# Queries' cosine from ScalarE's copy for every second item, and two reorderings on VectorE, in a gated local-attention stack

## The chip, the cores and the metric

One Trainium2 chip, eight cores, one program on all of them; each core works on its own half of one of four sequences, and no core talks to another. The metric is the device time of the slowest core in microseconds (us), the median of three runs. Engines are named as in the profile: PE is TensorE (PEld its weight loads), DVE is VectorE, ACT is ScalarE, POOL is GpSimd, SP is SyncE, which only issues DMAs here.

## The reference

The result is `x + s * silu(f)`, with `s` a full attention layer (16 heads of 8) of the normalised input and `f` a stack of six layers of 128 features. The stack is what the change touches, and nearly all of the time. Cut to what matters:

```python
for i in range(6):
    x = attn_layer(shift_tokens(x), Wqkv[i], q_scale[i], k_scale[i], Wo[i]) + x
    x = ffn_layer(shift_tokens(x), ln_g[i], ln_b[i], W1[i], b1[i], W2[i], b2[i]) + x

def attn_layer(x, Wqkv, qs, ksc, Wo):          # 16 heads of 64, windows of 32
    q, k, v = heads(x @ Wqkv)
    q, k = l2norm(q) * qs, l2norm(k) * ksc
    q = q * cos * scale + rotate_half(q) * sin * scale
    k = k * cos / scale + rotate_half(k) * sin / scale
    return merge(local_attention(q, k, v)) @ Wo     # each window sees itself and the one before

def ffn_layer(x, g, bln, W1, b1, W2, b2):
    xn = (x - mean(x)) / sqrt(var(x) + 1e-05) * g + bln
    a, gate = split(xn @ W1 + b1)
    return a * gelu(gate) @ W2 + b2
```

## The kernel before, in words

Everything stays in SBUF, features on the partitions and tokens along the free axis. A core's tokens are 32-token windows, cut into two halves of up to eight windows; a layer's work on one half is a *part* (12 parts: even ones the first half, odd ones the second). A part's attention is done in two *items* of eight heads (four pairs of heads): item `i` is part `i // 2`, group `i % 2`, so **even items are the first group of a part**. There are 24 items. Later layers need fewer windows in the first half, so the even parts shrink.

Each engine runs its own list of steps, waiting on semaphores for the others. The lists are written out by hand in the table `ORDER`: four strings for each engine, and `in_order(i, ...)` runs string `i % 4` for round `i` = -1, 0, 1, ... A round works on several items at once: a step with lag 1 works on item `i + 1`, lag 0 on item `i`, lag -1 on item `i - 1`. So round `i` projects item `i + 1`, and **even items are projected in odd rounds**. Odd rounds also hold the gated feed-forward of a part whose variance was begun in the round before, and its output `xa` is the input of the projections in the same round.

The names in the strings, with the lines of their instructions:

- PE: `Q`, `K`, `V` projections of queries, keys, values (into PSUM `bQ`, `bK`, and `bQ` again: values overwrite the queries), `N` sums of squares, `S` scores, `O` outputs, `Y` output projection, `C` and `A` mean and variance, `H` and `D` up- and down-projection, `U` biases. All have line L377.
- ACT: `q`, `k` scaled copies of queries and keys out of PSUM into SBUF (`qE`, `kE`, L753), `sq`, `sk` squares (L761), `v` values (L718), `E` exponentials (L776), `ce`, `L` squares and inverse root of the variance (L789, L798, L800), `r` roots of the norms, `G`, `g`, `X` gelu with its table loads.
- POOL: `uq`, `uk` sine products of the copies (L1259), `jq`, `jk` joins of cosine and sine part (L1268), `W` outer product of the norms (L1278), `n0`, `n1` normalising of outputs (L1287). In rounds 1, 5, 9, ... `n1` stands between `jq` and `jk`, in rounds 3, 7, 11, ... behind `jk`.
- DVE: `cq`, `ck` cosine products of queries (L982) and keys (L985), `hq`, `hk` shuffles of the sine products (L993), `n` steps of the norms (L1000, L1006, L918, L921, L924, L1012), `w0`, `w1` scores times `W` and their minimum (L1023, L1026), `t` and `T` transposes of probabilities and outputs (L1033, L1053), `s` inverse sums (L1040, L1045), `y` residual (L1068 to L1075), `d` the four steps of the variance (L1082 to L1091), `G0` to `G2` gated blocks (L1108), `z` next input `xa` (L1120 to L1128), `u` biases (L1102).

Before the change the cosine of the queries reads PSUM and scales on the way, and waits for the squares; that of the keys reads ScalarE's copy in SBUF:

```python
v.wait_ge((sq_ok[0], k_ev)[t], i + 1)
if t == 0:
    v.scalar_tensor_tensor(qr[par][:, :, 0:n], bQ..., scale, turn_by, ALU.mult, ALU.mult)
else:
    v.tensor_tensor(kr[g][:, :, W * ka:W * e], kE[:, :, 0:n], turn_by, ALU.mult)
```

Since values overwrite `bQ`, `V` on PE waits for everything that reads the queries there: the copy (`q_ev`), the squares (`sq_ok[0]`) and the cosine (`cos_ok[0]`). Item 0 is projected ahead of the table, beside the first stage (the full attention layer).

Of the kernel before, what the change touches and what calls it, by code (L numbers as in the profile page):

```python
# [16 lines left out]
W = 32  # L17
# [48 lines left out]
         "G g0 g1 g2 X E0 q sq k sk E1 v r k+ sk+ q+ sq+ E0+ E1+",  # L66
         "ce v L r",
         "G g0 g1 g2 X Z E0 q sq k sk E1 v r k+ sk+ q+ sq+ E0+"),
    DVE=("T1 w0 cq w1 y t0 t1 hq hk d d d d n n ck s s T0+ G0+ n n n n",
# [3 lines left out]
    POOL=("n0 n1 uq uk jq jk n0+ W",  # L73
          "uq uk jq n1 jk W n0+",
          "n1 uq uk jq jk W n0+",
# [11 lines left out]
def gated_stack_kernel(nc, x, wq0, wl0, wk0, wv0, vec0, wog0, qkv, wo, par, w1, w2,  # L87
                       rot, mask, const, flag, out):
    f32, bf16 = mybir.dt.float32, mybir.dt.bfloat16
    ALU, ACT, AX = mybir.AluOpType, mybir.ActivationFunctionType, mybir.AxisListType  # L90

    ctx = ExitStack()
    with ctx:
# [35 lines left out]
        kr = [sb(f"kr{g}", [128, GP, NWIN * W]) for g in range(2)]  # L129
        V = [sb(f"V{g}", [128, NWIN, 128]) for g in range(2)]  # L130
        rk_row = [sb(f"rk_row{g}", [128, 2, NWIN + 1, W]) for g in range(2)]
        qr = [sb(f"qr{k}", [128, GP, MAXT]) for k in range(2)]
        temps = sb("temps", [128, 10, GP * MAXT])
        qE, kE, uq, uk, sqq, sqk = (temps[:, n].rearrange("p (k t) -> p k t", k=GP) for n in range(6))
# [103 lines left out]
        def need(eng, s, n):  # L238

            if n > 0:  # L240
                eng.wait_ge(s, n)
# [133 lines left out]
        def _(pe):  # L375
# [50 lines left out]
            def value(i, half):  # L426
                part, g, _, ka, _, e = place(i)
                pe.wait_ge(q_ev, i + 1)
                pe.wait_ge(sq_ok[0], i + 1)
                pe.wait_ge(cos_ok[0], i + 1)  # L430
                for w in halves(ka, e, half):
                    for pp in range(2):
                        for hh in range(2):
                            r = 64 * pp + 32 * hh
                            o = mm(bQ[r:r + 32, 128 * (w - ka):128 * (w - ka) + 128].rearrange("p (k c) -> p k c", k=2),
                                   xa[:, W * w:W * w + W], slab[:, part // 2 % 2, GP * g + pp:GP * g + GP:2, 2, 64 * hh:64 * hh + 64])
                if half:
                    o.then_inc(v_mm, 1)
# [277 lines left out]
        def _(act):  # L716
# [29 lines left out]
            def project(i, t):  # L746
                part, _, _, ka, _, e = place(i)
                n, src = (e - ka) * W, (bQ, bK)[t].rearrange("p (k t) -> p k t", k=GP)
                act.wait_ge((q_mm, k_mm)[t], i + 1)
                if t:  # L750
                    need(act, cos_ok[t], i)
                need(act, u_ok[t], i)
                act.activation((qE, kE)[t][:, :, 0:n], src[:, :, 0:n], ACT.Identity,  # L753
                               scale=scale(part // 2, t)).then_inc((q_ev, k_ev)[t], 1)
# [125 lines left out]
        def _(v):  # L880
# [93 lines left out]
            def cosine(i, t):  # L974
                part, g, par, ka, _, e = place(i)
                n = (e - ka) * W
                v.wait_ge((sq_ok[0], k_ev)[t], i + 1)
                need(v, s_mm, 2 * i - 2)
                turn_by = rot_sb[:, 2 * t:2 * t + 1, W * ka:W * e].broadcast_to([128, GP, n])
                if t == 0:  # L980
                    scale = par_all[:, NPAR * (part // 2):NPAR * (part // 2) + 1]
                    v.scalar_tensor_tensor(qr[par][:, :, 0:n], bQ.rearrange("p (k t) -> p k t", k=GP)[:, :, 0:n], scale, turn_by,  # L982
                                           ALU.mult, ALU.mult).then_inc(cos_ok[t], 1)
                else:
                    v.tensor_tensor(kr[g][:, :, W * ka:W * e], kE[:, :, 0:n], turn_by, ALU.mult).then_inc(cos_ok[t], 1)  # L985

            SWAP = [(i + 16) % 32 for i in range(32)]

# [416 lines left out]
```

## Time and profile before

| | us |
|---|---|
| median of 3 runs (488.02 to 488.2) | 488.18 |
| the profiled execution | 488.58 |
| span of its slowest core, which the profile shows | 486.8 |
| spans of all cores in it | 480.4 to 486.8 |
| busy on that core: PE / DVE / ACT / POOL | 415.1 / 352.3 / 272.0 / 254.0 |

The 1.8 us between the execution and its span lie around the span. Start times are counted from the start of the span. No engine is busy all the time: the work of a round passes from engine to engine, and the busy shares (85, 72, 56 and 52%) are means over stretches that wait for different engines. A row of the timeline gives the start, the duration, the engine, the line, what is written and read, the shape, and in brackets how long the engine had been idle before it and which engine ended that.

### The profile page before, as it was taken

How to read it: one execution, taken by the hardware profiler on the slowest of the kernel's cores; microseconds unless marked ns; L12 is line 12 of the kernel's file. 1: busy time of each engine (PE TensorE's matmuls, PEld its weight loads, DVE VectorE, ACT ScalarE, POOL GpSimd, SP SyncE). 2: the span in 40 equal slices, each digit the busy share in tenths (PEclk: the TensorE clock that was granted, in tenths of full speed). 3: DMA queues.
4: the chain of work that ended last, by engine and by line, in shares of the span. 5: the costliest groups of instructions: out<-in, count | busy, mean ns of one | idle time of the engine just before them, and what ended most of it. 6: DMA issues, size and time to landing. Idle time of an engine off the chain costs nothing.

```text
span 486.8 us, 20948 instructions; the slowest of 8 cores (480.4 to 486.8 us)
## 1 busy us (share of the span) xinstructions
PE 415.1 (85%) x8903; PEld 319.2 (66%) x8903; DVE 352.3 (72%) x870; ACT 272.0 (56%) x824; POOL 254.0 (52%) x183
## 2 busy tenths in 40 slices
PE   2786897887998989998989979889798897889885
PEld 1464322666876868877777768777677776777663
DVE  5549764485896994896878968779776787767843
ACT  3130357636557656657566675566745566475533
POOL 6353001455855854855738657377562766447520
PEclk9978589997999997999999999999999999999999
DMA  6763000011111111111111121111211112000000
GB/s 143 213 122 109 2 1 3 18 36 30 42 42 52 35 36 34 36 40 54 51 35 36 36 75 51 36 35 36 73 53 34 36 36 76 17 3 3 3 4 12
DMA packets 20268, 21.74 MB, mean 45 GB/s; under 512 B 2033, under 2 KB 18720, under 8 KB 20128
## 3 DMA queue, kind: packets, MB, share of 16 engines
q1 hardware_dynamic: 19960, 19.74, 14.6%
q8 instruction: 71, 1.16, 1.0%
q10 hardware_dynamic: 216, 0.66, 0.7%
q14 instruction: 21, 0.17, 0.1%
HBM read 18.67 MB, written 0.52 MB: 39 GB/s over the span
## 4 chain that ended last, share of the span: by engine, by line
PE 38%; DVE 26%; issue 14%; ACT 11%; POOL 7%; DMA 1%; ACTq 1%; SPq 0%; DVEq 0%; POOLq 0%
PE PS L377 38%; ACT temps L776 7%; POOL weights L1278 4%; DVE temps L993 3%; DVE qr L982 2%; POOL kr L1268 2%; DVE mx L1211 2%; ACT temps L761 2%; DVE root_t L918 2%; DVE temps L1033 2%; DVE temps L1023 2%; DVE kr L985 1%; DVE low L1026 1%; POOL qr L1268 1%; DVE ss_t L1000 1%
## 5 line engine op out<-in xcount | busy, mean ns | idle before, releaser
L1259 POOL TENSOR_TENSOR temps<-temps,rot_sb 128x768 f32<-128x768 f32 (+5 forms) x48 | 83.3, 1754 | 65.3 <-ACT temps L753 65.3
L776 ACT ACTIVATE temps<-temps,low 128x64 f32<-128x64 f32 x256 | 85.8, 340 | 39.9 <-DVE low L1026 39.8
L377 PE MATMUL PS<-xa,slab 128*128 128x192 f32 (+5 forms) x384 | 75.3, 348 | 6.2 <-DVE xa L1060 3.1
L377 PE MATMUL PS<-V,temps 32*32 32x64 f32 x4064 | 70.9, 216 | 5.8 <-DVE temps L1033 3.6
L377 PEld LDWEIGHTS PS<-V,temps 32*32 32x32 f32 x4064 | 60.0, 105 | 20.9 <-issue 11.5
L753 ACT ACTIVATE temps<-PS,par_all 128x768 f32<-128x768 f32 (+5 forms) x48 | 42.0, 874 | 56.4 <-PE PS L377 53.7
L377 PEld LDWEIGHTS PS<-xa,slab 128*128 128x128 f32 x384 | 64.5, 202 | 12.0 <-issue 8.6
L1268 POOL TENSOR_TENSOR kr<-kr,temps 128x768 f32<-128x768 f32 (+5 forms) x24 | 41.8, 1743 | 43.1 <-DVE kr L985 35.9
L1268 POOL TENSOR_TENSOR qr<-qr,temps 128x768 f32<-128x768 f32 (+5 forms) x24 | 42.9, 1788 | 26.9 <-DVE temps L993 26.8
L377 PE MATMUL PS<-slab,xa 128*32 128x128 f32 x1104 | 36.8, 283 | 16.7 <-DVE qr L982 16.7
L776 ACT ACTIVATION_READ_ACCUMULATOR temps<-temps,low 128x1 f32 x256 | 49.0, 191 | 0.0
L1278 POOL TENSOR_TENSOR weights<-rk_row,rn 128x768 f32<-128x768 f32 (+4 forms) x24 | 31.9, 1331 | 30.6 <-DVE rk_row L1012 30.6
L993 DVE STREAM_SHUFFLE temps<-temps 128x768 f32<-128x768 f32 (+5 forms) x48 | 46.9, 1001 | 0.0
L1287 POOL TENSOR_TENSOR oT<-oT,rd_row 128x384 f32<-128x384 f32 (+4 forms) x48 | 43.1, 908 | 5.8 <-DVE rd_row L1045 5.5
L982 DVE SCALAR_TENSOR_TENSOR qr<-PS,par_all,rot_sb 128x768 f32<-128x768 f32 (+5 forms) x24 | 23.5, 980 | 29.8 <-ACT temps L761 29.8
L377 PEld LDWEIGHTS PS<-slab,xa 128*32 128x32 f32 x1104 | 30.5, 113 | 20.8 <-issue 20.5
L377 PE MATMUL PS<-kr,qr 64*32 64x64 f32 (+1 forms) x2048 | 40.2, 225 | 0.7 <-POOL kr L1268 0.7
L377 PE MATMUL PS<-temps,const_sb 128*64 128x192 f32 (+5 forms) x384 | 38.8, 336 | 0.0
L761 ACT ACTIVATE temps<-PS 128x768 f32<-128x768 f32 (+5 forms) x48 | 37.4, 779 | 1.8 <-issue 1.8
L377 PEld LDWEIGHTS PS<-kr,qr 64*32 64x32 f32 x2048 | 32.3, 111 | 8.6 <-issue 6.8
L1023 DVE TENSOR_TENSOR temps<-PS,weights 128x384 f32<-128x384 f32 (+4 forms) x48 | 24.4, 509 | 18.3 <-POOL weights L1278 10.5
L377 PE MATMUL PS<-xc,w_sb 128*128 128x192 f32 (+9 forms) x144 | 29.6, 329 | 9.3 <-DVE xc L1091 7.0
(124 smaller groups left out, 701.3 us busy)
## 6 DMA issues: line engine op xcount, KB each, us to landing
slab<-qkv SPq DMA_DIRECT2D x40, 192.0 KB, 2.4
wo_sb<-wo SPq DMA_DIRECT2D x10, 256.0 KB, 2.9
w_sb<-w SPq DMA_DIRECT2D x6, 341.0 KB
slab<-qkv SPq DMA_DIRECT2D x1, 1536.0 KB, 11.6
rot_sb<-rot SPq DMA_DIRECT2D x1, 896.0 KB, 13.3
w_sb<-w SPq DMA_DIRECT2D x6, 128.0 KB
kst<-kst SPq DMA_DIRECT2D x2, 288.0 KB
wo_sb<-wo SPq DMA_DIRECT2D x1, 512.0 KB, 4.1
```

The lines of the kernel that those rows point to most:

```text
L377: return pe.matmul(o, l, r, start=start, stop=stop, **k)
L753: act.activation((qE, kE)[t][:, :, 0:n], src[:, :, 0:n], ACT.Identity, scale=scale(part // 2, t)).then_inc((q_ev, k_ev)[t], 1)
L761: act.activation((sqq, sqk)[t][:, :, 0:n], src[:, :, 0:n], ACT.Square).then_inc(sq_ok[t], 1)
L776: n = act.activation(seg, seg, ACT.Exp, bias=low[:, par, p, w:w + 1], scale=-1.0, accum_out=psums[:, par, p, w:w + 1])
L918: v.tensor_tensor(t, a, r, ALU.mult).then_inc(s, 1)
L982: v.scalar_tensor_tensor(qr[par][:, :, 0:n], bQ.rearrange("p (k t) -> p k t", k=GP)[:, :, 0:n], scale, turn_by, ALU.mult, ALU.mult).then_i ...
L993: v.stream_shuffle(a, a, SWAP).then_inc(sh_ok[t], 1)
L1023: v.tensor_tensor(mine, bank(4 + p)[:, 0:64 * nq].rearrange("p (w c) -> p w c", c=64), weights[:, p, 0:nq, :], ALU.mult).then_inc(x_ok, 1)
L1259: pool.tensor_tensor((uq, uk)[t][:, :, 0:n], (qE, kE)[t][:, :, 0:n], rot_sb[:, 2 * t + 1:2 * t + 2, W * ka:W * e].broadcast_to([128, GP, n ...
L1268: pool.tensor_tensor(r, r, (uq, uk)[t][:, :, 0:n], ALU.add).then_inc(r_ok[t], 1)
L1278: pool.tensor_tensor(weights[:, :, 0:nq, :], rows, rn[:, par, 0:2, qa - ka:e - ka].unsqueeze(3).broadcast_to([128, 2, nq, 2 * W]), ALU.mul ...
L1287: pool.tensor_tensor(a, a, rd_row[:, par, p, 0:nq].rearrange("p w c -> p (w c)").unsqueeze(1).broadcast_to([128, 2, W * nq]), ALU.mult).th ...
```

## The change

Three things. For even items the queries' cosine on DVE reads ScalarE's copy `qE` and waits for that copy; `V` on PE then no longer waits for the cosine, and the copy of a later item waits, in turn, for the cosine that reads it. In even rounds `hk` goes behind the variance's four steps `d` and two steps `n` of the norms. In odd rounds `G2` goes ahead of the transpose `T1`.

```diff
-    DVE=("T1 w0 cq w1 y t0 t1 hq hk d d d d n n ck s s T0+ G0+ n n n n",
-         "G1 T1 G2 w0 z w1 cq t0 u hq n n hk ck t1 T0+ n n n n s s",
-         "T1 w0 cq w1 y t0 t1 hq hk d d d d n n ck s s T0+ G0+ n n n n",
-         "G1 T1 G2 w0 z w1 cq t0 hq n n hk ck t1 T0+ n n n n s s"),
+    DVE=("T1 w0 cq w1 y t0 t1 hq d d d d n n hk ck s s T0+ G0+ n n n n",
+         "G1 G2 T1 w0 z w1 cq t0 u hq n n hk ck t1 T0+ n n n n s s",
+         "T1 w0 cq w1 y t0 t1 hq d d d d n n hk ck s s T0+ G0+ n n n n",
+         "G1 G2 T1 w0 z w1 cq t0 hq n n hk ck t1 T0+ n n n n s s"),
...
                 pe.wait_ge(sq_ok[0], i + 1)
-                pe.wait_ge(cos_ok[0], i + 1)
+                if i % 2:
+                    pe.wait_ge(cos_ok[0], i + 1)
...
                 act.wait_ge((q_mm, k_mm)[t], i + 1)
-                if t:
-                    need(act, cos_ok[t], i)
+                need(act, cos_ok[t], i)
...
-                v.wait_ge((sq_ok[0], k_ev)[t], i + 1)
+                v.wait_ge(k_ev if t else sq_ok[0] if i % 2 else q_ev, i + 1)
...
-                if t == 0:
+                if t == 0 and i % 2:
...
-                    v.tensor_tensor(kr[g][:, :, W * ka:W * e], kE[:, :, 0:n], turn_by, ALU.mult).then_inc(cos_ok[t], 1)
+                    dst = kr[g][:, :, W * ka:W * e] if t else qr[par][:, :, 0:n]
+                    v.tensor_tensor(dst, (qE, kE)[t][:, :, 0:n], turn_by, ALU.mult).then_inc(cos_ok[t], 1)
```

TensorE's order stays as it is; what moves is a wait. The difference at the keys, values and norms of an even item (values are the rows `PS<-slab,xa`, keys stand ahead, norms behind; in brackets the semaphores):

```order
 L377 MATMUL PS<-xa,slab 128x224 [waits xa_hi,ss_tr,xa_lo,ld_qkv1]
 L377 MATMUL PS<-xa,slab 128x224
-L377 MATMUL PS<-slab,xa 32x128 [waits cos_ok0,sq_ok0,q_ev]
+L377 MATMUL PS<-slab,xa 32x128 [waits sq_ok0,q_ev]
 L377 MATMUL PS<-slab,xa 32x128 x15
-L377 MATMUL PS<-slab,xa 32x128 [waits cos_ok0,sq_ok0,q_ev]
+L377 MATMUL PS<-slab,xa 32x128 [waits sq_ok0,q_ev]
 L377 MATMUL PS<-slab,xa 32x128 x11
 L377 MATMUL PS<-temps,const_sb 64x224 [waits sq_ok1,sq_ok0,k_ev]
```

The values of an even item now wait for ScalarE alone; those of odd items wait as before.

VectorE in an even round, from the transposes `t0`, `t1` to the keys' cosine, before (L993 stands for `hq` and `hk`, L1082 to L1091 for `d`, L1000 and L1006 for the first two `n`, L985 for `ck`):

```order
L1033 STREAM_TRANSPOSE temps<-temps 128x384 x2
L993 STREAM_SHUFFLE temps<-temps 128x4x192 x2
L1082 SCALAR_TENSOR_TENSOR PS<-PS,rstd 128x192
L1085 SCALAR_TENSOR_TENSOR xc<-PS,par_all,rstd 128x192
L1088 SCALAR_TENSOR_TENSOR PS<-PS,rstd 128x192
L1091 SCALAR_TENSOR_TENSOR xc<-PS,xc 128x192
L1000 STREAM_TRANSPOSE ss_t<-PS 128x192
L1006 TENSOR_SCALAR root_a<-ss_t 128x4x6
L985 TENSOR_TENSOR kr<-temps,rot_sb 128x4x192
```

and with the change, whose lines on VectorE are one later:

```order
L1034 STREAM_TRANSPOSE temps<-temps 128x384 x2
L994 STREAM_SHUFFLE temps<-temps 128x4x192
L1083 SCALAR_TENSOR_TENSOR PS<-PS,rstd 128x192
L1086 SCALAR_TENSOR_TENSOR xc<-PS,par_all,rstd 128x192
L1089 SCALAR_TENSOR_TENSOR PS<-PS,rstd 128x192
L1092 SCALAR_TENSOR_TENSOR xc<-PS,xc 128x192
L1001 STREAM_TRANSPOSE ss_t<-PS 128x192
L1007 TENSOR_SCALAR root_a<-ss_t 128x4x6
L994 STREAM_SHUFFLE temps<-temps 128x4x192
L986 TENSOR_TENSOR kr<-temps,rot_sb 128x4x192
```

One of the two shuffles now stands behind six instructions that it stood ahead of.

VectorE at the start of an odd round, from `G1` to the queries' cosine, before (`G1`, `G2` are L1108, `T1` is L1053, `z` L1120 to L1128):

```order
L1108 SCALAR_TENSOR_TENSOR hid<-PS,hbias,hid 128x192
L1053 STREAM_TRANSPOSE oT<-PS 128x384
L1108 SCALAR_TENSOR_TENSOR hid<-PS,hbias,hid 85x192
L1023 TENSOR_TENSOR temps<-PS,weights 128x384
L1026 TENSOR_REDUCE low<-temps 128x6
L1120 SCALAR_TENSOR_TENSOR xa<-PS,par_all,xT 64x192
...
L982 SCALAR_TENSOR_TENSOR qr<-PS,par_all,rot_sb 128x4x192
```

and with the change:

```order
L1109 SCALAR_TENSOR_TENSOR hid<-PS,hbias,hid 128x192
L1109 SCALAR_TENSOR_TENSOR hid<-PS,hbias,hid 85x192
L1054 STREAM_TRANSPOSE oT<-PS 128x384
L1024 TENSOR_TENSOR temps<-PS,weights 128x384
L1027 TENSOR_REDUCE low<-temps 128x6
L1121 SCALAR_TENSOR_TENSOR xa<-PS,par_all,xT 64x192
...
L986 TENSOR_TENSOR qr<-temps,rot_sb 128x4x192
```

The two gated blocks now stand side by side, and the queries' cosine has become a product of two operands in SBUF (`temps` holds the copy, `rot_sb` the cosines).

## Rows read from the trace of the kernel before

**Rows 1.** The page's first line.

```profile
span 486.8 us, 20948 instructions; the slowest of 8 cores (480.4 to 486.8 us)
```

**Rows 2.** The chain of waits over the whole span: start, duration, what ran.

```profile
25.47 1.29 DVE qr L982
26.90 9.66 PE PS L377 x93
...
256.67 2.99 PE PS L377 x64
...
265.18 1.49 POOL weights L1278
```

**Rows 3.** Waits: who waited for whom, us in total, times, the longest.

```profile
POOL kr L1268 <- DVE kr L985: 35.9, 23, 2.2
...
DVE qr L982 <- ACT temps L761: 29.8, 12, 5.5
...
DVE temps L1023 <- POOL weights L1278: 10.5, 16, 1.3
```

**Rows 4.** Timeline of an odd round (round 9, with `n1` ahead of `jk`).

```profile
253.87 0.90 ACT L753 ACTIVATE temps<-PS,par_all 128x768 f32<-128x768 f32 x1 [1.18 <-PE PS L377]
254.67 0.80 ACT L761 ACTIVATE temps<-PS 128x768 f32<-128x768 f32 x1
254.85 3.60 POOL L1259 TENSOR_TENSOR temps<-temps,rot_sb 128x768 f32<-128x768 f32 x2 [5.08 <-ACT temps L753]
...
255.51 1.02 DVE L982 SCALAR_TENSOR_TENSOR qr<-PS,par_all,rot_sb 128x768 f32<-128x768 f32 x1 [2.29 <-ACT temps L761]
...
258.40 1.82 POOL L1268 TENSOR_TENSOR qr<-qr,temps 128x768 f32<-128x768 f32 x1
...
260.18 0.87 POOL L1287 TENSOR_TENSOR oT<-oT,rd_row 128x320 f32<-128x320 f32 x1
...
261.12 0.94 DVE L985 TENSOR_TENSOR kr<-temps,rot_sb 128x768 f32<-128x768 f32 x1
...
262.13 1.81 POOL L1268 TENSOR_TENSOR kr<-kr,temps 128x768 f32<-128x768 f32 x1 [1.09 <-DVE kr L985]
...
262.80 1.18 DVE L918 TENSOR_TENSOR root_t<-root_a,rn 128x24 f32<-128x24 f32 x1
```

**Rows 5.** Timeline of the first stage, item 0.

```profile
26.41 2.37 POOL L1259 TENSOR_TENSOR temps<-temps,rot_sb 128x1024 f32<-128x1024 f32 x1 [1.45 <-ACT temps L753]
...
27.92 1.94 DVE L985 TENSOR_TENSOR kr<-temps,rot_sb 128x1024 f32<-128x1024 f32 x1
28.73 3.35 POOL L1268 TENSOR_TENSOR qr<-qr,temps 128x1024 f32<-128x1024 f32 x1
```

**Rows 6.** Timelines of POOL and of DVE in round 0, item 1.

```profile
102.09 2.35 POOL L1268 TENSOR_TENSOR qr<-qr,temps 128x1024 f32<-128x1024 f32 x1 [3.37 <-DVE temps L993]
...
103.57 0.92 DVE L1006 TENSOR_SCALAR root_a<-ss_t 128x32 f32<-128x32 f32 x1
```

**Rows 7.** Timeline of an odd round without `n1` ahead of `jk` (round 11).

```profile
289.48 1.53 POOL L1268 TENSOR_TENSOR qr<-qr,temps 128x640 f32<-128x640 f32 x1
...
291.87 0.81 DVE L985 TENSOR_TENSOR kr<-temps,rot_sb 128x640 f32<-128x640 f32 x1
```

**Rows 8.** Timeline of an even round (round 8): shuffles, variance, first gated block.

```profile
239.87 1.03 DVE L993 STREAM_SHUFFLE temps<-temps 128x768 f32<-128x768 f32 x1
...
241.67 0.36 ACT L800 ACTIVATE rstd<-rstd 128x192 f32<-128x192 f32 x1
...
242.06 0.37 DVE L1082 SCALAR_TENSOR_TENSOR PS<-PS,rstd 128x192 f32<-128x192 f32 x1 [0.21 <-ACT rstd L800]
...
244.86 1.82 POOL L1268 TENSOR_TENSOR kr<-kr,temps 128x768 f32<-128x768 f32 x1 [2.00 <-DVE kr L985]
...
246.20 0.42 DVE L1108 SCALAR_TENSOR_TENSOR hid<-PS,hbias,hid 128x192 f32<-128x192 f32 x1 [0.29 <-ACT hid L826]
```

**Rows 9.** Groups of instructions by line: count, busy us, mean ns of one, idle before.

```profile
L1053 DVE STREAM_TRANSPOSE oT<-PS 128x384 f32<-128x384 f32 (+4 forms) x48 | 24.3, 507 | 2.1 <-PE PS L377 2.0
```

## The prediction

> **What bounds it.** The page's first line comes first: eight cores run the same program in 480.4 to 486.8 us and the slowest counts [rows 1]. TensorE is the busiest engine, but the chain of waits is a relay, so each term below is read at its place in the chain. Two links of the chain are what the change is about: the queries' cosine on VectorE, behind ScalarE's squares and ahead of TensorE's values (25.47, 26.90; 256.67), and GpSimd's outer product W, at 265.18 [rows 2]. The waits say how often: VectorE's cosine L982 waits 29.8 us in 12 places for the squares, and the scores' weighing L1023 waits 16 times for W, 10.5 us; GpSimd's last join waits 23 times for the keys' cosine, 35.9 us [rows 3]. The reader is to see how one odd round runs [rows 4]: ScalarE's copy q ends at 254.77, GpSimd's sine starts at 254.85, the squares end at 255.47, the cosine runs 255.51 to 256.53, the values start at 256.67. GpSimd then works without a gap to 261.05, and waits 1.09 us for the keys' cosine (261.12 to 262.06) before the join at 262.13. The small step L918 at 262.80 takes 1.18 us and ends 0.04 after that join does.
>
> I call a pass through the order table a round; round i projects item i+1.
>
> **Part 1, the values without the cosine.** In the odd rounds the values would start 0.14 us behind the squares, not behind the cosine: 255.61 for 256.67, 1.06 sooner. Whether that reaches the end hangs on Part 2. At item 0 it does: the values at 26.90 head 9.66 us of unbroken TensorE work [rows 2], the cosine of 1.29 goes from between, and nothing there waits for VectorE's shuffle: 26.90 less about 25.5, **-1.4**. Its bounds are 0 (a transfer of the first stage ends that run) and -1.4.
>
> **Part 2, the cosine from the copy.** It now multiplies two operands in SBUF, as the keys' cosine does (0.94 us against 1.02 from PSUM [rows 4]), and can start at 254.81, as VectorE follows ScalarE by 0.04 and GpSimd by 0.08. That puts it 0.04 ahead of GpSimd's sine, a multiply of SBUF too. No row shows this pair; the nearest are in the first stage [rows 5]. There the keys' cosine, issued at 27.92 under GpSimd's sine (26.41 to 28.78), took 1.94 us and ended 1.1 after the sine, and GpSimd's next join took 3.35 us, against 2.35 for the same size [rows 6]. So the two exclude each other, and each way costs the whole of the other's time. L918 is another such wait [rows 4]; the cosine from PSUM beside the sine is not (1.02 us).
>
> The Trainium skill ("SBUF — State Buffer", Who interferes with whom) states it as a lock: a VectorE instruction with two SBUF inputs and a GpSimd instruction that reads SBUF exclude each other for the whole instruction, and whoever issues first keeps it. The rows agree; by that rule the lead of 0.04 us gives the sum below, whereas every long wait of VectorE in these rows has GpSimd as the holder, which would give the first rival.
>
> With the cosine first, rounds 1, 5, ... 21, worked for one of them [rows 4]: cosine to 255.75, sine products 3.60 to 259.38, join of the queries 1.82 to 261.2. The keys' cosine is ready by about 260.4 and sits behind that join, 261.2 to 262.2 (262.06 now). GpSimd's normalising, which ran before it, now comes behind: 0.87 to 263.1, so the last join starts at 263.1 for 262.13. Its 1.09 us of slack has paid twice 0.94. W follows that join by 1.24 now, and by some 0.1 less then, since one of the small steps slips in ahead of it: **+0.85**. The 1.06 of Part 1 ends at the second half of the outputs, which waits for VectorE's turn t1 behind the keys' cosine. The same with each round's own times gives 0 in round 1 and 0.3 in round 5 (TensorE's own work ends later than W there), 0.6, 0.5 and 0.5 in the last three, whose slack is larger and whose items are shorter: together **+2.75** for the six.
>
> Rounds 3, 7, ... 19 have no normalising ahead of the last join. Join of the queries to 291.01, 0.81 later 291.82; the keys' cosine starts at 291.87 now [rows 7]. So **0**, five times. The cover is that wait of GpSimd; gone, each would cost up to 0.8.
>
> The bounds of Parts 1 and 2 behind the first stage: no exclusion at all, 0.95 sooner in 11 rounds, -10.4; GpSimd first, worked below, +11.5.
>
> **Part 3, the keys' shuffle behind the variance.** VectorE works in order. In round 8 [rows 8] the queries' shuffle ends at 240.90, the variance's root on ScalarE at 242.03; the keys' shuffle (about 1.0 us) fills that gap, and VectorE waits only 0.21 for the root. Now the gap stays empty: the four variance steps still start at 242.06, and the shuffle and the keys' cosine come behind, 0.95 later. Of that the gated block's own wait of 0.29 hides a part, but the last join, 245.8 for 244.86, then holds up L918 and the steps that lead to W: **+1.0**. Rounds 2, 4, 6 and 12 are like it, 0.75 to 0.9; five together 4.3.
>
> Where the root is there in time (rounds 10, 14, 18, 22) the variance does start about 0.9 sooner, but the norms' step L1006, which would then come before the shuffle, meets GpSimd's join of the queries. The trace has that meeting once [rows 6]: it started at 103.57 with the join at 102.09 to 104.44, and took 0.92 us. So the shuffle and all behind it wait for the join: 0.5 to 0.8 each, 2.8. Round 0 has no variance. L1006, without the shuffle ahead of it (its items are a third larger than those of [rows 8], so about 1.35), would be ready at 102.3, just behind that join's start, would still wait to 104.44, and would have the shuffle behind it: 1.3. In rounds 16 and 20 the gated block's wait is longer and items are short: 0.5 for both. Sum **+8.9** for twelve rounds. The lower bound is 0 (all of it under the wait for W), the upper 12 times the shuffle's 1.0, 12.
>
> **Part 4, third gated block before the transpose.** It lets the down-projection start about 0.5 us (one transpose [rows 9]) sooner. But the next input, z, stands behind w0 and its minimum on VectorE, and w0 waits for W [rows 3]: **0**. If W came sooner, up to 0.5 would show in each of 11 rounds; the transpose, put later, is wanted only by the second scores, behind the down-projection.
>
> **Sum.** -1.4 + 2.75 + 0 + 8.9 + 0 = +10.2 on the profiled execution's 488.58 us, 498.8. The runs' median, 488.18, is 0.4 below that execution: **498.4 us**.
>
> **Rivals.**
> - GpSimd gets the port first, although released 0.04 later. Its sine runs to 256.65, the cosine behind it to 257.6; queries' shuffle, joins and t1 all come 1.25 later in the six rounds (7.5 for 2.75), and 0.8 later in the five others (4.0 for 0): +8.75, 507. For it: the waits in [rows 4 to 6]. Against it: the order of release.
> - Faster: the cosine neither delays the sine nor is delayed. It decides where GpSimd's sine starts behind the copy: within 0.15 us of it, the join of the queries still ends before the keys' cosine is ready, the 1.06 of the values reaches W, and -10.4 stands in place of +2.75: -10.4 + 8.9 - 1.4 = -2.9, 485.3. For it: 12 waits of VectorE go, all on the chain. Against it: [rows 5].
> - Both moves are hidden, since W or TensorE ends later anyway: 488.2. For it: round 1. Against it: w0's 16 waits for W.
> - Only the five rounds with an empty gap pay: 4.3 + 0 to 2, less 1.4: about 492.
>
> **How the numbers follow.** The forecast's case has 0.55, its own range being 494 to 503 (4.4 either way, half of its largest term). GpSimd first 0.13; faster 0.17; hidden 0.07; the partial case 0.08. A measurement here tells 0.2%, 1 us, from no change. So faster 0.17, same 0.07, slower 0.76. The range, 484 to 504, takes in all but GpSimd's case and the tails of two others. Within it too lies which core's TensorE clock falls when: the cores differ by 6.4 us.
>
> **What would show it.** In the changed profile: the sine L1259 starting 0.9 later behind q in odd rounds, with L1268 of the keys some 0.9 later from q where a normalising stands ahead; VectorE idle 0.7 to 1.0 ahead of the first variance step in rounds 2, 4, 6, 8, 12; L1006 of about 0.5 to 1 us in the late rounds; W later against the round's first projection by 0.5 to 1 in most rounds; values 1 us sooner but t1 not. The prediction is wrong if sine and cosine run side by side, or if the wait of w0 for W shrinks while W is not later.

## The result, and the profile after

The changed kernel takes 495.44 us in the median against 488.1 us for the kernel before on the same chip: a ratio of 1.0144, 95% interval 1.0117 to 1.0170, so 5.7 to 8.3 us slower. (In some executions, one of this kernel's four among them, the cores of one die get a lower clock; the ratios leave these out, and shuffle_only's profile below, the only one taken in such an execution (cores 0 to 3), is read on cores 4 to 7 or beside undisturbed profiles.) The forecast was 498.4 us within 484 to 504: slower, and by 10 us instead of 7. The profiled execution took 494.34 us; the first line of its page, the shares of its chain and the sine's group:

```profile
span 492.6 us, 20948 instructions; the slowest of 8 cores (485.5 to 492.6 us)
...
PE 42%; DVE 29%; issue 12%; ACT 7%; POOL 5%; DMA 4%; SPq 0%; DVEq 0%; POOLq 0%; ACTq 0%
...
L1260 POOL TENSOR_TENSOR temps<-temps,rot_sb 128x768 f32<-128x768 f32 (+5 forms) x48 | 92.4, 1943 | 61.2 <-ACT temps L753 61.1
```

VectorE's and GpSimd's lines are one higher than before (the sine L1259 is L1260 now). The slowest core went from 486.8 to 492.6 us, the fastest from 480.4 to 485.5 [rows 1]. GpSimd's busy time grew, in the sine above all: 48 of them take 1.94 us each.

The waits of VectorE (what waited, for whom, us in total, times, longest), to be read beside [rows 3]:

```profile
DVE qr L986 <- ACT temps L753: 17.1, 12, 2.4
DVE temps L994 <- POOL temps L1260: 14.6, 12, 2.3
DVE temps L1024 <- POOL weights L1279: 11.0, 18, 1.3
...
DVE PS L1083 <- ACT rstd L800: 9.2, 9, 2.1
```

The 12 waits of the cosine for the squares (29.8 us) have become 12 waits for the copy (17.1), but the queries' shuffle now waits 12 times for GpSimd's sine (14.6). VectorE stands idle ahead of the first variance step, 9.2 us in nine places; before the change it was 3.6 in five:

```profile
DVE PS L1082 <- ACT rstd L800: 3.6, 5, 2.1
```

The weighing waits for W as long as before (11.0 for 10.5).

Round 9 again, in the timeline of VectorE, GpSimd and ScalarE's copies on the slowest core (start, us, engine, line, operation; in brackets the idle time before it and what ended it), to be read beside [rows 4]:

```profile
254.07 0.90 ACT L753 ACTIVATE temps<-PS,par_all 128x768 f32<-128x768 f32 x1 [0.79 <-PE PS L377]
255.01 0.96 DVE L986 TENSOR_TENSOR qr<-temps,rot_sb 128x768 f32<-128x768 f32 x1 [1.18 <-ACT temps L753]
255.05 2.60 POOL L1260 TENSOR_TENSOR temps<-temps,rot_sb 128x768 f32<-128x768 f32 x1 [4.68 <-ACT temps L753]
...
259.39 1.82 POOL L1269 TENSOR_TENSOR qr<-qr,temps 128x768 f32<-128x768 f32 x1
...
260.39 1.64 DVE L986 TENSOR_TENSOR kr<-temps,rot_sb 128x768 f32<-128x768 f32 x1
261.16 1.59 POOL L1288 TENSOR_TENSOR oT<-oT,rd_row 128x320 f32<-128x320 f32 x1
261.95 0.50 DVE L1034 STREAM_TRANSPOSE temps<-temps 128x320 f32<-128x320 f32 x1
...
262.11 0.90 ACT L753 ACTIVATE temps<-PS,par_all 128x768 f32<-128x768 f32 x1 [2.13 <-DVE kr L986]
...
262.71 1.80 POOL L1269 TENSOR_TENSOR kr<-kr,temps 128x768 f32<-128x768 f32 x1
262.77 1.78 DVE L918 TENSOR_TENSOR root_t<-root_a,rn 128x24 f32<-128x24 f32 x1
```

The order of the forecast is there. The cosine starts 0.04 us after the copy, the sine 0.04 behind it, and that sine takes 2.60 us where the next one takes 1.82: it was held 0.78 us, the cosine not at all (0.96). The join of the queries starts 5.32 us behind the copy for 4.53; the keys' cosine, issued at 260.39 under that join, takes 1.64 and the normalising behind it 1.59 for 0.87. The last join starts 8.64 us behind the copy (8.26 before), and W, at 265.75, 11.68 (11.31). So this round's W is 0.37 later, where 0.85 was worked out. And the round's other end is earlier: the next round's first copy, at 262.11, comes 3.64 us ahead of W (2.76 before).

The even rounds show Part 3, in two kinds of rows of the same core: VectorE's first variance step L1083 with the wait before it, and the norms' step L1007:

```profile
138.39 0.40 DVE L1083 SCALAR_TENSOR_TENSOR PS<-PS,rstd 128x224 f32<-128x224 f32 x1 [0.92 <-ACT rstd L800]
241.75 0.37 DVE L1083 SCALAR_TENSOR_TENSOR PS<-PS,rstd 128x192 f32<-128x192 f32 x1 [1.18 <-ACT rstd L800]
274.35 0.33 DVE L1083 SCALAR_TENSOR_TENSOR PS<-PS,rstd 128x160 f32<-128x160 f32 x1 [0.18 <-ACT rstd L800]
275.89 0.27 DVE L1007 TENSOR_SCALAR root_a<-ss_t 128x24 f32<-128x24 f32 x1
291.11 1.58 DVE L1007 TENSOR_SCALAR root_a<-ss_t 128x20 f32<-128x20 f32 x1
398.69 0.83 DVE L1007 TENSOR_SCALAR root_a<-ss_t 128x24 f32<-128x24 f32 x1
```

In rounds 2 and 8 the gap that the shuffle filled stays empty, 0.92 and 1.18 us. In rounds 14, 18 and 22 the norms' step meets the join of the queries and takes 0.68, 0.83 and 0.84 us (the row at 398.69 is round 18's). Round 10's did not wait (0.27 at 275.89). The row at 291.11 is from an odd round, 11: there the later join now catches that step, which the forecast had at 0.

**Where it went, round by round.** A round's step is the time from one W to the next, the middle value of the eight cores (the lower of the middle two). The table gives step after minus step before, for the changed kernel and for four kernels with single parts of it, which the next section introduces:

```
round        changed  shuffle  cosine  gated  shuffle+gated
1              +0.95    +0.19   +0.56   0.00      +0.19
2              +0.75    +0.76   -0.48  -0.09      +0.77
3              -0.25    +0.05   -0.25  -0.04      -0.04
4              +0.75    +0.75   +0.01   0.00      +0.76
5              +0.20    -0.01   +0.48  -0.28      -0.28
6              +0.66    +0.91   -0.23  -0.01      +0.90
7              -0.21    +0.01   -0.22  +0.01      +0.01
8              +0.63    +0.64   -0.27  -0.13      +0.74
9              -0.03    +4.29   +0.36  -0.39      -0.38
10             +0.33    +0.35    0.00   0.00      +0.34
11             +0.52     0.00   +0.51  +0.01      +0.01
12             +0.50    +0.61   -0.04  +0.07      +0.55
13             +0.02    +0.01   +0.22  -0.19      -0.20
14             +0.48    +0.48    0.00   0.00      +0.48
15             +0.26    +0.24   +0.25   0.00      -0.01
16             -0.34    +0.68   -0.72  +0.02      +0.47
17             -0.19     0.00   +0.07  -0.03      -0.29
18             +0.60    +0.60   -0.02  -0.01      +0.61
19             +0.02    +1.94   +0.02   0.00      +0.01
20             -0.31    -0.43   -0.32  +0.23      -0.05
21             +0.10    +0.01   +0.10  +0.01      +0.02
22             +0.61    +0.59   -0.01  -0.01      +0.61
```

The changed kernel's column adds up to +6.05. Its even rounds hold 4.66 of that. Two numbers in the shuffle's column stand out, +4.29 and +1.94. In both rounds TensorE's granted clock is 0.50 for 6.5 us or more on six of the eight cores, and on no core before the change (in round 19 these take 14.39 us or longer, the two others 12.45 and 12.66, for 12.66 before). Most of the study is about the first of them.

### The profile page after: what moved, and what is told of

It reads as the page before. It is cut to its first block, busy times and chain, and to the rows that moved or that the text cites. A ratio compares the mean times of both kernels' runs of the same rounds, so it can differ in the third digit from the quotient of the medians.

```text
span 492.6 us, 20948 instructions; the slowest of 8 cores (485.5 to 492.6 us)
## 1 busy us (share of the span) xinstructions
PE 417.6 (85%) x8903; PEld 320.3 (65%) x8903; DVE 368.5 (75%) x870; ACT 271.2 (55%) x824; POOL 267.1 (54%) x183
## 4 chain that ended last, share of the span: by engine, by line
PE 42%; DVE 29%; issue 12%; ACT 7%; POOL 5%; DMA 4%; SPq 0%; DVEq 0%; POOLq 0%; ACTq 0%
PE PS L377 41%; DVE kr L986 4%; ACT temps L776 4%; POOL weights L1279 3%; DVE root_t L918 3%; DVE temps L994 3%; DVE mx L1212 2%; POOL kr L1269 2%; DVE ss_t L1001 2%; DMA kst<-oT 1%; DVE temps L1034 1%; DVE temps L1024 1%; DVE hid L1109 1%; DVE rk_row L1013 1%; DMA kst<-kst 1%
## 5 line engine op out<-in xcount | busy, mean ns | idle before, releaser
L1260 POOL TENSOR_TENSOR temps<-temps,rot_sb 128x768 f32<-128x768 f32 (+5 forms) x48 | 92.4, 1943 | 61.2 <-ACT temps L753 61.1
L1288 POOL TENSOR_TENSOR oT<-oT,rd_row 128x384 f32<-128x384 f32 (+4 forms) x48 | 47.4, 999 | 5.9 <-DVE rd_row L1046 5.4
L377 PE MATMUL PS<-slab,xa 128*32 128x128 f32 x1104 | 35.8, 278 | 4.4 <-ACT temps L761 2.9
L1024 DVE TENSOR_TENSOR temps<-PS,weights 128x384 f32<-128x384 f32 (+4 forms) x48 | 24.4, 508 | 17.1 <-POOL weights L1279 11.0
L377 PEld LDWEIGHTS PS<-slab,xa 128*32 128x32 f32 x1104 | 29.4, 111 | 8.5 <-issue 4.4
L866 ACT ACTIVATE temps<-PS 128x576 f32<-128x576 f32 x32 | 20.0, 652 | 26.2 <-PE PS L377 26.1
```

The costliest lines, as they stand in the source:

```text
L377: return pe.matmul(o, l, r, start=start, stop=stop, **k)
L866: act.activation(PT[lot % 2][:, c], unit_banks(n)[:, :, 0:NQ], ACT.Exp).then_inc(a_exp, 1)
L1024: v.tensor_tensor(mine, bank(4 + p)[:, 0:64 * nq].rearrange("p (w c) -> p w c", c=64), weights[:, p, 0:nq, :], ALU.mult).then_inc(x_ok, 1)
L1260: pool.tensor_tensor((uq, uk)[t][:, :, 0:n], (qE, kE)[t][:, :, 0:n], rot_sb[:, 2 * t + 1:2 * t + 2, W * ka:W * e].broadcast_to([128, GP, n ...
L1288: pool.tensor_tensor(a, a, rd_row[:, par, p, 0:nq].rearrange("p w c -> p (w c)").unsqueeze(1).broadcast_to([128, 2, W * nq]), ALU.mult).th ...
```

## The experiments

Three theories were set against each other first. **P**: the prediction's terms hold, part by part. **C**: the shuffle costs more than forecast and the cosine pays some back. **H**: the shuffle costs half and the cosine is worth nothing. All times below are ratios against the kernel before, each of interleaved runs on one chip, times 487.4 us.

### The parts alone

**shuffle_only**, Part 3 alone (the same edit in both even rows of VectorE's order):

```diff
-    DVE=("T1 w0 cq w1 y t0 t1 hq hk d d d d n n ck s s T0+ G0+ n n n n",
+    DVE=("T1 w0 cq w1 y t0 t1 hq d d d d n n hk ck s s T0+ G0+ n n n n",
```

> The kernel before with Part 3 alone: the keys' shuffle behind the variance's steps, in the even rounds. Theory P (the prediction's terms stand, each by itself): +8.9 us. Theory C (read from the changed kernel's trace: in the even rounds W follows the first copy 13.0 us later in sum than before, and that loss is in the shuffle's move alone, while the cosine pays some of it back): +11 to +13. Theory H (the shuffle's move costs half of what was forecast, as the steps from one W to the next show, and the cosine is worth nothing): +4 to +5.

Measured: 1.026 [1.0214, 1.0307], **+12.7 us**. C's number, but not by C's reason: the even rounds 2 to 22 add up to +5.94 in the table, and round 0 gives +1.20 (from its first copy to W, 19.38 to 20.58). That is 7.1, below P's 8.9. (In shuffle_gated, further down, the even rounds 2 to 22 add up to +6.18.) The rest lies in the odd rounds (+6.7 in the table), where nothing was moved.

**cosine_only**, Parts 1 and 2 alone:

```diff
-                pe.wait_ge(cos_ok[0], i + 1)
+                if i % 2:
+                    pe.wait_ge(cos_ok[0], i + 1)
...
-                v.wait_ge((sq_ok[0], k_ev)[t], i + 1)
+                v.wait_ge(k_ev if t else sq_ok[0] if i % 2 else q_ev, i + 1)
```

and the operand of the multiply, as in the change.

> The kernel before with Parts 1 and 2 alone: even items' cosine from ScalarE's copy, values of even items without the wait. Theory P: -1.4 + 2.75 = +1.35 us. Theory C: a gain of 4 to 7 us, because the next round's first copy follows the odd round's one 6.0 us sooner in sum (and the first W about 0.7 sooner). Theory H: within 1 us of no change. In all three the sine ends 0.8 later from the copy in odd rounds and W of these rounds is later from the copy by 0 to 0.6.

Measured: 486.39 us, 0.9959 [0.9931, 0.9988], **-2.0 us**: between C and H, faster than the kernel before. The rounds add up to 0 in the table: +1.79 in the six with a normalising ahead of the last join, +0.31 in rounds 3, 7, ... 19, and -2.08 in the even rounds. The gain is ahead of them, in the first stage: W of round 0 comes at 106.14 us in the mean of the eight cores, 107.64 before.

**gated_only**, Part 4 alone (the same edit in both odd rows):

```diff
-         "G1 T1 G2 w0 z w1 cq t0 u hq n n hk ck t1 T0+ n n n n s s",
+         "G1 G2 T1 w0 z w1 cq t0 u hq n n hk ck t1 T0+ n n n n s s",
```

> The kernel before with Part 4 alone: the third gated block ahead of the transpose T1. Theory P: 0, within 0.5 us, since the next input stands behind the weighing's wait for W. Theory C: up to -1, as in four even rounds the next projection follows W 0.2 to 0.4 sooner. A rival (G): -3 to -5, the down-projection's 0.5 us sooner reaching the end in most of 11 rounds, so that the two other parts together would cost +10.

Measured: 0.9974 [0.9945, 1.0003], -1.3 us, not surely different from 0; G falls, and P and C are not told apart. Three steps moved, rounds 5, 9 and 13 (-0.86 together).

**cosine_gated**, the changed kernel with Part 3 undone (both even rows):

```diff
-    DVE=("T1 w0 cq w1 y t0 t1 hq d d d d n n hk ck s s T0+ G0+ n n n n",
+    DVE=("T1 w0 cq w1 y t0 t1 hq hk d d d d n n ck s s T0+ G0+ n n n n",
```

> The changed kernel with Part 3 undone (the keys' shuffle ahead of the variance as before). Theory P: +1.35 us against the kernel before, so that undoing Part 3 gives back about 5 of the +6 to +7 measured. Theory C: -4 to -7, faster than both kernels. Theory H: within 1 us of no change. If it differs from the sum of cosine alone and gated alone by over 1 us, the two act on each other.

Measured: 0.9988 [0.996, 1.0017], -0.6 us: H. So the shuffle's move costs 7.6 us on top of the two other parts (1.0144 less 0.9988), but 12.7 by itself. Something in the other two parts saves 5 us that the shuffle alone loses. The two parts also fail to add up: -2.0 and -1.3 by themselves would make -3.3. Of the 2.7 us between, 2.1 lie ahead of round 1: W of round 0 comes at 108.27 us in the mean of the cores, against 106.14 in cosine_only. Why is not shown.

### What the shuffle alone loses

In shuffle_only the step of round 9 takes about 16.7 us on two cores, as before, and 20.85 to 21.05 on the other six, cores 4 to 7 among them. TensorE's timeline on core 7 at the down-projection of round 9 (the expectations below count it to round 8), and then a windows view of the same stretch (span, busy us of PE, PEld, DVE, ACT, POOL with counts, then the granted clock as a share of 2.4 GHz, DMA share, GB/s):

```profile
245.21 0.76 PE L377 MATMUL PS<-kr,qr 64*32 64x64 f32 x40
247.42 2.26 PE L377 MATMUL PS<-hid,w_sb 128*128 128x192 f32 x6 [1.44 <-DVE hid L1108]
```

```profile
246.00:248.00 2.00, 0.58 (x2) 0.61 (x3) 1.58 (x5) 0.80 (x1) 1.26 (x1) 0.83 0.00 0
248.00:250.00 2.00, 2.00 (x11) 1.29 (x9) 0.96 (x3) 1.26 (x8) 0.00 (x0) 0.50 0.00 0
...
254.00:256.00 2.00, 2.00 (x7) 2.00 (x7) 0.00 (x0) 0.70 (x1) 0.00 (x0) 0.50 0.00 0
256.00:258.00 2.00, 2.00 (x11) 2.00 (x10) 1.06 (x2) 1.11 (x3) 1.72 (x1) 0.61 0.00 0
```

TensorE waits 1.44 us for the third gated block L1108, which stands behind the transpose T1 on VectorE; at the end of that wait its granted clock falls from 1.00 to 0.50, that is from 2.4 to 1.2 GHz, and the clock stays there for some 10 us (the last two microseconds, at 0.61, are mixed). The six products of the down-projection take 2.26 us for 1.22. Before the change the same wait is 1.03 to 1.05 on all cores and the clock stays at 1.00.

So a new theory **K**: beyond its 7 us of waits the shuffle costs low clock, brought on by that wait; and it is Part 4, not the cosine, that shortens the wait and spares it. The rival **L** gives that to the cosine.

**shuffle_gated**, Parts 3 and 4, the edits of shuffle_only and gated_only together:

> The kernel before with Parts 3 and 4: keys' shuffle behind the variance, third gated block ahead of the transpose T1. With the shuffle alone TensorE waited 1.44 us for the third gated block before the down-projection of round 8, and its granted clock then fell to 0.50 (six of eight cores; the step to the next W took 21.0 us for 16.7). Theory K (the low clock, started by that wait, is what the shuffle cost beyond its 7 us of waits, and the third gated block ahead of T1 takes the wait back to 1.05): +5 to +8 us against the kernel before, no step of 21 us. Theory L (the cosine's change spares the clock in the changed kernel): +11 to +13, clock low in rounds 8 and 9 as with the shuffle alone.

**shuffle_cosine**, Parts 1, 2 and 3, those of shuffle_only and cosine_only:

> The kernel before with Parts 1, 2 and 3, so the changed kernel without the third gated block's move. Theory K: +9 to +13 us, with the low clock after the down-projection's wait of 1.4 us in most cores. Theory L: +5 to +8, the clock as in the changed kernel.

Measured: shuffle_gated 1.0147 [1.0108, 1.0187], +7.2 us; shuffle_cosine 1.0297 [1.0264, 1.0330], +14.5 us. K holds and L falls. The cosine's change gives the shuffle nothing, and the changed kernel stands where shuffle and gated block alone stand. The same row on core 7 of shuffle_gated, and then the windows of that stretch:

```profile
247.68 1.22 PE L377 MATMUL PS<-hid,w_sb 128*128 128x192 f32 x6 [1.05 <-DVE hid L1108]
```

```profile
246.00:248.00 2.00, 0.95 (x42) 0.82 (x38) 1.89 (x7) 1.44 (x2) 1.01 (x1) 1.00 0.04 13
248.00:250.00 2.00, 2.00 (x49) 1.54 (x48) 1.54 (x4) 0.59 (x4) 0.26 (x1) 1.00 0.00 0
```

The third gated block no longer waits for T1, so 0.39 us of the wait go, and the clock stays at 1.00 on six of the eight cores (two fell there with the 1.05 as well). In shuffle_cosine the wait is 1.44 and six of eight cores take 21.04 to 21.08 us for the step of round 9, the two others 17.05.

**shuffle_busy** is shuffle_only with products in that wait, in every part's down-projection, so that TensorE has something to do there:

```diff
                 for j in range(HN):
+                    if j == 2:
+                        for _ in range(3):
+                            mm(bF[1][:, 0:256], centre, const_sb[:, 0:256])
                     pe.wait_ge(h_ok[j], part + 1)
```

> The kernel before with Part 3 alone, as in shuffle_only, and three matrix products of 256 columns, whose result is overwritten by the next product, in front of TensorE's wait for the third gated block. They give TensorE some 0.7 us of work in a wait of 1.0 to 1.5 us and change no wait of another engine. Theory K: the clock stays at 1.00 behind round 8, and of shuffle_only's +12.7 us 4 to 6 go: +6 to +9. Rival M (the steps of 21 us are a longer wait for something else, with the low clock a companion): +12 to +14.

Measured: 1.0165 [1.0130, 1.0200], +8.0 us: K, and M falls. Core 7 once more, timeline and windows:

```profile
247.35 1.53 PE L377 MATMUL PS<-const_sb 128*128 128x256 f32 x6 [0.72 <-DVE hid L1111]
248.72 1.14 PE L377 MATMUL PS<-hid,w_sb 128*128 128x192 f32 x6
```

```profile
246.00:248.00 2.00, 1.28 (x43) 1.10 (x39) 1.85 (x7) 1.43 (x2) 1.02 (x1) 1.00 0.06 20
248.00:250.00 2.00, 2.00 (x12) 1.55 (x10) 1.08 (x3) 0.60 (x4) 0.24 (x1) 1.00 0.00 0
```

The products were dearer than assumed, 1.53 us together for the expected 0.7 (each shows as two rows of the trace). So the down-projection starts later than with the shuffle alone, and the odd rounds pay for that, +4.1 us in sum. Yet no core has a low stretch from round 2 to round 22, and the kernel is 4.7 us faster than shuffle_only. Here a longer chain at 2.4 GHz beats a shorter one at 1.2.

### The order of cosine and sine

**cosine_late** is cosine_only with the even items' cosine issued later, behind the squares:

```diff
-                v.wait_ge(k_ev if t else sq_ok[0] if i % 2 else q_ev, i + 1)
+                v.wait_ge(k_ev if t else sq_ok[0], i + 1)
```

> cosine_only with one wait changed: the even items' cosine still reads ScalarE's copy, but waits for the squares again, so that GpSimd's sine is already running when it is issued. Theory P (two SBUF operands and GpSimd exclude each other, whoever is first keeps it): the sine takes its 1.76 us again, the cosine ends with or behind it, 2.0 to 2.9 us behind the copy instead of about 1.0, the queries' shuffle and join come later; against cosine_only +4 to +8 us, as the first rival of the prediction worked out 1.25 and 0.8 a round. Rival N (the copy as operand costs nothing and the order does not matter): within 1 us of cosine_only, cosine of about 0.94 us beside the sine.

Measured: 1.0162 [1.0126, 1.0198], against cosine_only's 0.9959 some 9.9 us slower: P's mechanism, and more than its 8, for a reason that follows the rows. Round 9 on core 7 of cosine_only, then of cosine_late (timeline of VectorE and GpSimd):

```profile
248.29 0.96 DVE L986 TENSOR_TENSOR qr<-temps,rot_sb 128x768 f32<-128x768 f32 x1 [1.58 <-ACT temps L753]
248.33 4.39 POOL L1260 TENSOR_TENSOR temps<-temps,rot_sb 128x768 f32<-128x768 f32 x2 [5.08 <-ACT temps L753]
...
252.57 0.19 DVE L1007 TENSOR_SCALAR root_a<-ss_t 128x24 f32<-128x24 f32 x1
```

```profile
252.06 4.33 POOL L1260 TENSOR_TENSOR temps<-temps,rot_sb 128x768 f32<-128x768 f32 x2 [5.08 <-ACT temps L753]
...
252.71 1.99 DVE L986 TENSOR_TENSOR qr<-temps,rot_sb 128x768 f32<-128x768 f32 x1 [2.28 <-ACT temps L761]
...
256.51 1.70 DVE L1007 TENSOR_SCALAR root_a<-ss_t 128x24 f32<-128x24 f32 x1
```

With a lead of 0.04 us the cosine takes 0.96; issued 0.65 behind the sine it takes 1.99, to 254.70. The queries' shuffle starts at 255.17, 3.11 us behind the sine's start for 2.65, and the norms' step, thereby later, runs into the join of the queries: 1.70 us for 0.19. That second meeting was not in the rival's working. The Trainium skill ("SBUF — State Buffer", Who interferes with whom) says that issue order, not the shape of the operation, decides who is blocked; the two traces agree. GpSimd gains nothing by going first: its two sine products take 4.33 us together for 4.39, since the second one now stands behind the cosine.

Not all of the 9.9 us is this waiting. Late in round 3 the later order lengthens a wait of TensorE for the transposed probabilities too (core 1 of cosine_only, then of cosine_late):

```profile
154.96 0.87 PE L377 MATMUL PS<-V,temps 32*32 32x64 f32 x48 [1.11 <-DVE temps L1034]
```

```profile
156.83 0.87 PE L377 MATMUL PS<-V,temps 32*32 32x64 f32 x48 [2.17 <-DVE temps L1034]
```

Seven cores of cosine_late wait 2.17 or 2.18 us there. On six of them the granted clock then falls to 0.50, and their step of round 4 is 18.04 to 18.11 us; on the two others it is 16.74 and 16.76, as in cosine_only. Late in round 17 all eight wait 2.15 to 2.18 (1.21 to 1.25 in cosine_only), all eight fall, and round 18 is 0.76 longer. So about 2 of the 7.3 us by which the rounds are longer than in cosine_only go with low clock.

### Feeding the other waits

Before the change half of the cores already had a low stretch of this kind in round 5. TensorE's row at that round's down-projection on the slowest core, and the windows behind it:

```profile
181.46 1.22 PE L377 MATMUL PS<-hid,w_sb 128*128 128x192 f32 x6 [1.53 <-DVE hid L1108]
```

```profile
176.00:180.00 4.00, 3.93 (x134) 2.90 (x123) 3.85 (x11) 2.78 (x5) 3.04 (x2) 1.00 0.17 48
180.00:184.00 4.00, 2.54 (x54) 2.18 (x55) 3.26 (x8) 1.55 (x7) 1.47 (x1) 0.87 0.02 6
184.00:188.00 4.00, 4.00 (x26) 3.83 (x19) 1.44 (x3) 1.17 (x8) 0.00 (x0) 0.50 0.15 49
```

Round 5's step is 19.68 to 19.71 us on the four cores with it and 16.90 or 16.91 on the four without: 2.8 us. With the gated block first (gated_only) the wait is 1.06 to 1.08 and no core falls.

**before_fed** is the kernel before with three such products in round 5's wait and six in two waits of round 1; **cosine_fed** is cosine_only with the same. All of them write a bank that the next product there overwrites:

```diff
                 r = slice(32 * p, 32 * p + 32)
                 mm(bank(4 + p)[:, 0:64 * (e - qa)], ident4[r, :], mask_sb[r, 64 * qa:64 * e])
+                if i == 1 and p == 0:
+                    for _ in range(2):
+                        mm(bF[1][:, 0:256], centre, const_sb[:, 0:256])
...
+                if (i, p, second) == (0, 1, 1):
+                    for _ in range(4):
+                        mm(bF[1][:, 0:256], centre, const_sb[:, 0:256])
                 pe.wait_ge(pt_ok, 2 * i + p + 1)
...
+                    if j == 2 and part == 1:
+                        for _ in range(3):
+                            mm(bF[1][:, 0:256], centre, const_sb[:, 0:256])
                     pe.wait_ge(h_ok[j], part + 1)
```

> The kernel before with nine products of 256 columns, overwritten later, in three waits of TensorE ahead of which its clock falls there: three in front of the second part's down-projection (wait of 1.53 us), four in front of the last outputs and two in front of the first scores of round 1 (1.28 and 0.63). Theory K (it is these waits that bring the low clock): no stretch at 0.50 at 104 to 112 us or at 180 to 188, each of which holds 6.8 us at the low level; a gain of 2 to 4 us. Rival M: no gain, clock falls all the same.

> cosine_only (Parts 1 and 2) with the same nine products. If the two gains add up, 482 to 485 us, 3 to 6 below the kernel before and faster than both kernels. If the low clock stays, as cosine_only (486.4, -2.0).

Measured: before_fed 0.9998 [0.9973, 1.0022], cosine_fed 0.9958 [0.9935, 0.9982], 485.39 us. The low stretch of round 5 is gone on every core of both. In round 1 it only moved:

```profile
104.00:108.00 4.00, 3.20 (x119) 2.39 (x118) 2.59 (x6) 0.00 (x0) 2.46 (x2) 1.00 0.20 53
108.00:112.00 4.00, 2.51 (x16) 2.21 (x14) 2.12 (x4) 2.96 (x15) 0.00 (x0) 1.00 0.18 51
112.00:116.00 4.00, 1.86 (x36) 1.89 (x40) 2.54 (x4) 4.00 (x15) 3.67 (x3) 0.65 0.00 0
116.00:120.00 4.00, 4.00 (x52) 2.57 (x47) 0.27 (x1) 1.55 (x6) 2.78 (x2) 0.50 0.17 49
```

(before_fed, core 0; before the change 104 to 112 was the low stretch.) TensorE's next wait, 3.63 us for the cosine of item 2, brings it on instead, and the step of round 1 is 1.40 longer. The gain forecast for before_fed did not come: what round 5 gave on half the cores, round 1 and the products' own time took. cosine_fed stands level with cosine_only; both are the versions that beat both kernels, by 0.4%.

## Why the prediction was right, and where it missed

The sign and the main term were right, and the sum was 10.2 where 7 came out. Step by step:

- **Part 1, -1.4 at the first stage.** W of round 0, mean over the cores: 106.1 to 106.5 in cosine_only, cosine_late and cosine_fed against 107.64, so 1.1 to 1.5 sooner. The two kernels with cosine and shuffle (107.7 and 107.9) come 0.6 to 0.8 sooner than the mean of the three with the shuffle and without the cosine (108.54). cosine_gated is an exception (108.3), and before_fed and gated_only, which leave the cosine alone, come at 107.5 and 107.3, so these means are good to some 0.4 us. About right, but not as worked out: low clock went with the wait for the cosine, which the term left out. On the slowest core before, and then on that of the changed kernel, the values start at 26.90 and 24.42 us and the first scores of that stage at 36.16 and 33.13, 3.0 sooner (PE's timeline and one row of windows each):

```profile
26.90 3.64 PE L377 MATMUL PS<-slab,xa 128*32 128x128 f32 x64 [2.13 <-DVE qr L982]
...
28.00:30.00 2.00, 2.00 (x44) 2.00 (x40) 2.00 (x3) 0.00 (x0) 2.00 (x2) 0.50 0.76 185
```

```profile
24.42 1.96 PE L377 MATMUL PS<-slab,xa 128*32 128x128 f32 x64
26.77 1.95 PE L377 MATMUL PS<-temps,const_sb 128*64 128x256 f32 x16 [0.39 <-DMA kst<-oT]
...
33.13 0.39 PE L377 MATMUL PS<-kst,slab 96*128 96x512 bf16 x1 [1.63 <-DMA kst<-kst]
...
28.00:30.00 2.00, 2.00 (x14) 1.42 (x11) 1.42 (x2) 0.29 (x1) 2.00 (x1) 1.00 0.76 157
```

  Before, the granted clock fell to 0.50 during that wait of the values, or within 1.5 us of its end, on six of the eight cores. In the six kernels in which the values still wait for the cosine it did so on 25 of 48 cores, after waits of 1.3 to 3.0 us; in the six without, where TensorE stands idle 0 to 1.7 us ahead of the values, on none of 48. So the work of the 9.66 us ran at 2.4 GHz this time, and then met a transfer. By W of item 0 the changed kernel is 2.0 us ahead in the mean of the cores and cosine_only 2.3; by W of round 0 cosine_only keeps 1.5 of it, and in the changed kernel the shuffle's 1.2 of round 0 and the rest of that stage have used it up.
- **Part 2, +2.75 for rounds 1, 5, ... 21.** The mechanism, step for step, is in round 9 above; the size was too large: +1.79 in cosine_only. The sine was held 0.78 instead of 0.95, and the keys' cosine and the normalising together ended sooner behind the join than two full instructions one after the other (8.64 us behind the copy for 9.23 worked out). The 0 for rounds 3, 7, ... 19 is +0.31 in sum, but as -0.25 and -0.22 in rounds 3 and 7 against +0.51 and +0.25 in rounds 11 and 15, where the norms' step now meets the join.
- **The step that failed: "the 1.06 of Part 1 ends at the second half of the outputs".** It does not end there. Values 1.06 sooner let the next round's keys be projected sooner (in round 9 at 260.01, 5.94 us behind the first copy, for 6.94), the next copy follows the keys' cosine, and the even rounds get back 2.08 us in cosine_only. In cosine_only the first copy of every even round comes sooner behind the W ahead of it, by 0.30 to 1.51 us. In rounds 4, 10, 12, 14, 18 and 22 nearly all of that is lost again before the round's own W; rounds 2, 6, 8, 16 and 20 keep 0.23 to 0.72 each. So the cosine is worth 0 behind the first stage, not Part 2's +2.75.
- **Part 3, +8.9.** Measured 7.1: rounds 2, 4, 6, 8 and 12 together 3.67 (4.3 forecast), rounds 10, 14, 18 and 22 2.02 (2.8), round 0 1.20 (1.3), rounds 16 and 20 +0.25 (0.5 for both). The empty gap, the later last join, the norms' step under the join: all there, each some 0.1 to 0.2 us cheaper.
- **Part 4, 0.** Not 0. In waits it gives about -0.9 (rounds 5, 9 and 13). Its real worth was outside the argument, which looked for the next input z behind W: it shortens TensorE's wait for the third gated block by 0.4 us, and with the shuffle in the kernel that keeps low clock away. With the cosine the step from shuffle_cosine (+14.5) to the changed kernel (+7.0) is 7.5 us, without it the step from shuffle_only (+12.7) to shuffle_gated (+7.2) is 5.5; less the 0.9 of waits, the clock is 4.6 to 6.6 of it.
- **The clock** was named only as a spread between cores. It was a term: without Part 4 the forecast's +10 would have been too small (shuffle_cosine, +14.5). That the whole came within 3.2 us is in part luck: the low clock that the shuffle brings and Part 4, which keeps it away, are both left out of the sum, and nearly cancel.

The terms as measured, -1.1 + 1.79 + 0.31 - 2.08 + 7.1 - 0.9 = +5.1, and -1.4 for round 5's low stretch, which the change takes from four of eight cores (2.8 times a half): +3.7. The last W of the changed kernel is 4.95 later in the mean of the cores; the difference lies in how the parts meet. Round 1's step is +0.95 where shuffle and cosine by themselves add to 0.75, and single low stretches late in the changed kernel (on the slowest core at 405 to 415) are in that mean. The slowest core's span is 5.8 longer. What makes up the rest to the 7 of the timed runs, whose interval begins at 5.7, stays open.

The rivals: "GpSimd gets the port first" is what cosine_late does, and was false here, since the cosine started 0.01 to 0.05 us ahead of the sine in all twelve even items on all eight cores. "Faster" was half right: the cosine by itself is a gain of 2.0 us, but it is made in the first stage; in the rounds, what the values give the next round is what the held sine costs. "Both moves are hidden" is false by the 7 us. "Only the five rounds pay" is false: eleven of the twelve rounds pay with the shuffle alone.

## What to carry to other kernels

Read a moved instruction at TensorE's waits too, not only along the chain: here a wait that grew by 0.4 us, from 1.05 to 1.44, was followed on six of eight cores by a low clock that cost 4 us in that round, and work put into that wait, even useless work, brought it back. Read a wait that an edit takes away in the same manner. Of three edits made together, time each alone and in pairs: here one cost 12.7 us alone and 7.6 in company, and the one that looked worthless was what made the difference. Where an instruction of VectorE and one of GpSimd keep each other out, as this cosine and this sine do, see which is issued first: 0.04 us of lead was worth 9.9 us in this kernel, some 2 of them low clock.

## What the runs showed of the hardware

- The same wait of TensorE does not always bring the low clock: 1.44 us ahead of round 9's down-projection did on six of eight cores, in both kernels with it; 1.53 ahead of round 5's on four of eight before; 1.05 on none before and on two of eight in shuffle_gated. Nor did a longer wait do it more often: 1.71 us ahead of round 5's brought it on five of eight cores in shuffle_cosine. What sets the places and the cores apart stays open. A low stretch cost 2.8 us in round 5 and 4.0 to 4.4 in round 9.
- VectorE's small tensor-scalar step of 128x20 elements took 1.58 us under a join of GpSimd, and 0.18 away from one, while shuffles and transposes of VectorE run beside GpSimd's multiplies without delay (1.06 us at 257.70 in round 9, under the sine).
